# Every other group of score maxima copied to SBUF by ScalarE and folded there; last expert layer with four head buffers and transposes a head ahead

## Chip, cores and metric

One Trainium2 chip, one core. The metric is device time of one launch in microseconds (us). The kernel is written instruction by instruction with its own semaphores; what runs on each engine, and in which order, is what the code says.

## Reference, cut to what matters

A model of four layers over 128 tokens of width 256, each layer a cross attention to 12544 context rows of width 192, a self attention and a feed-forward part. Twelve parts run one after the other: l0x, l0a, l0f, l1x, ... l3f. The change touches l2x (cross attention with 16 heads of 64) and l3f (attention with experts for values and output).

```python
def _L2_xattn_ref(x, context, w_q, w_k, w_v, w_o, b_o):
    ...
    q = (x @ w_q).reshape(B, Sq, HEADS, DIM_HEAD).transpose(0, 2, 1, 3)
    k = (context @ w_k).reshape(B, Skv, HEADS, DIM_HEAD).transpose(0, 2, 1, 3)
    v = (context @ w_v).reshape(B, Skv, HEADS, DIM_HEAD).transpose(0, 2, 1, 3)
    sim = jnp.einsum('bhid,bhjd->bhij', q, k) * SCALE
    attn = jax.nn.softmax(sim, axis=-1)
    out = jnp.einsum('bhij,bhjd->bhid', attn, v)
    ...
def _L3_ffn_ref(...):          # H=16 heads, P=64, E=8 experts, K=2 of them used
    ...
        gv = _gate(x, Wsel_v)
        v = jnp.einsum('bsd,bhse,hedp->bhsp', x, gv, Wv)
        att = jax.nn.softmax(jnp.einsum('bhsp,bhtp->bhst', q, k) / np.sqrt(P), axis=-1)
        o = jnp.einsum('bhst,bhtp->bhsp', att, v)
        go = _gate(x, Wsel_o)
        return jnp.einsum('bhsp,bhse,hepd->bsd', o, go, Wo)
    ...
```

## The kernel before

**l2x, the maxima.** Before the softmax proper, one pass finds for each of the 16 heads and each of the 128 queries a maximum of the scores over all 12544 context rows (half precision is enough for it). The query and the key weights are multiplied first, into G1h (context channels 0 to 127) and G2b (the other 64 and a row for a constant). The context comes in 28 chunks of 448 columns: SyncE loads a chunk as c1 and c2 (two buffers each), ScalarE casts both to f16 (`cast`, L778 and L779), PE (`max_scores`) multiplies four groups of four heads, one PSUM bank per head, two matmuls each (L840 with 128 rows, L841 with 65). Groups alternate between banks 0 to 3 and 4 to 7. VectorE reduces each group, 128 x 4 x 448 straight from PSUM (`reduce`, L953), into newmax, and merges 16 maxima per chunk into runmax (`merge`, L944). PE waits for max_red_done before it writes a bank set again. After the last chunk the maxima go through a diagonal matrix into a row of the scores' product ("maxrow"), and the softmax pass over 98 tiles, twice, follows; it is not touched. In l0x and l3x the same kind of pass stands already in another form: sets of two heads with 64-row matmuls at L477, the even sets reduced by VectorE at L578, the odd ones copied to SBUF by ScalarE at L398 and folded by VectorE at L588, with the key and value projections (L205) between the sets on PE. At its end L619 folds 1792 f16 elements with 1792 others, and L620 reduces 1792.

**l3f.** SyncE loads per head the 8 experts' Wv (512 KB) into one of two buffers wst, in two DMAs (L2081) whose runs are 64 numbers long; PE multiplies the tokens with it (`values`, inside the helper at L205), VectorE multiplies by the gates (L2183) and sums over the experts (L2186). PSUM for this has two banks. Before it VectorE works out the gates (to 3059.8 us); after it come rotation, scores, softmax and head outputs o4. Then the same 16 heads again for the output: VectorE gates o4 into gv (L2221), PE transposes it (four times, L194), VectorE copies the transposes to gvT (L2226), PE multiplies by Wo (L2140) and adds all heads in one bank; Wo comes as Wv does (L2086). A load waits until the product that read its buffer is done.

The loops are hardware loops (`Fori`) with two chunks or heads in a body. `tile_slots(engine, total, unroll, (fn, lag), ...)` is an existing helper: for each slot s it calls each fn for s + lag, in the order given, so that (turned, 1), (out, 0) means: transposes of head s + 1, then product of head s.

## Time and profile before

| | us |
|---|---|
| median of 3 runs | 3232.45 (3230.01 to 3233.26) |
| the profiled execution | 3236.39 |
| its span | 3234.6 |
| PE, VectorE, ScalarE, GpSimd busy | 2508.6, 1717.2, 1536.8, 500.1 |
| VectorE's reductions at L953, 112 of them | 218.7 |
| granted PE clock over the span | 0.888 |

PE is busiest over the whole, but the stages differ, and the table's shares are averages over them. The span is followed from stage to stage: what counts in each is which wait ends last there. PE's busy time includes the time that a matmul takes to leave the array, so neighbours overlap. A reading of 1.00 for PEclk is 2.4 GHz, 0.5 is 1.2 GHz.

### The profile page before, as it was taken

What the parts mean: (1) busy time and instruction counts of PE and PEld (TensorE: products, weight loads), DVE (VectorE), ACT (ScalarE), POOL (GpSimd) and SP (SyncE); (2) the same over time, 40 slices, a digit from 0 to 9 for tenths busy, and PEclk for the clock granted to TensorE, in tenths of its full rate; (3) what the DMA queues carried; (4) which work ended last, traced back from release to release, by engine and by line L of the source; (5) the groups of instructions that cost most, each with busy time, mean ns of one, the idle gap of its engine ahead of it and who ended that gap; (6) DMA issues with size and microseconds to landing.
All of it is one profiled execution on the core that took longest, in us unless ns stands there. A gap on an engine that the chain in (4) does not pass through costs nothing.

```text
span 3234.6 us, 56767 instructions
## 1 busy us (share of the span) xinstructions
PE 2508.6 (78%) x21348; PEld 1570.5 (49%) x21348; DVE 1717.2 (53%) x2172; ACT 1536.8 (48%) x1927; POOL 500.1 (15%) x346
## 2 busy tenths in 40 slices
PE   5887996747887403887999999999954776999446
PEld 2333554633366302332777776777753332555225
DVE  6997674278733565998232222222335999000553
ACT  4886892034643000111666666666611776996000
POOL 1220000000000071000333333333301221000000
PEclk8998996689999555999999999999976998999778
DMA  4557882450000252111222222222203555775232
GB/s 158 177 182 174 203 206 67 146 200 28 0 1 0 90 168 73 43 43 43 68 71 70 73 66 70 73 70 70 62 5 127 163 174 151 146 149 136 41 76 93
DMA packets 197377, 319.79 MB, mean 99 GB/s; under 512 B 49132, under 2 KB 141192, under 8 KB 195992
## 3 DMA queue, kind: packets, MB, share of 16 engines
q1 hardware_dynamic: 192152, 301.54, 33.3%
q0 software_dynamic: 5120, 16.78, 1.8%
q8 instruction: 74, 1.21, 0.2%
q14 instruction: 31, 0.25, 0.0%
HBM read 265.14 MB, written 53.12 MB: 98 GB/s over the span
## 4 chain that ended last, share of the span: by engine, by line
PE 55%; DVE 26%; issue 10%; ACT 4%; POOL 2%; DMA 1%; DVEq 1%; SPq 0%; ACTq 0%; POOLq 0%
PE ps L205 26%; PE ps L876 12%; PE ps L523 5%; PE ps L514 5%; DVE big L578 4%; DVE newmax L953 4%; DVE big L588 3%; POOL big L1894 2%; PE ps L1461 2%; PE ps L194 1%; ACT big L431 1%; PE ps L1161 1%; PE ps L2140 1%; PE ps L477 1%; DVE big L640 1%
## 5 line engine op out<-in xcount | busy, mean ns | idle before, releaser
L205 PE MATMUL ps<-big 128*128 128x512 f16 (+6 forms) x3820 | 795.3, 351 | 69.3 <-POOL big L696 49.7
L205 PEld LDWEIGHTS ps<-big 128*128 128x128 f16 (+3 forms) x3820 | 373.3, 109 | 391.0 <-issue 124.2
L975 DVE TENSOR_TENSOR big<-big 128x1024 f16<-128x1024 f32 x196 | 240.1, 1225 | 587.8 <-ACT big L795 587.8
L876 PE MATMUL ps<-big 128*128 128x193 f16 x4704 | 424.3, 246 | 0.0
L431 ACT ACTIVATE big<-ps 128x1024 f32<-128x1024 f32 x392 | 400.4, 1024 | 43.1 <-PE ps L514 16.4
L876 PEld LDWEIGHTS ps<-big 128*128 128x128 f16 x4704 | 398.0, 97 | 46.8 <-DVE big L975 0.5
L999 POOL TENSOR_TENSOR big<-big 128x578 f16<-128x578 f32 x196 | 291.2, 1487 | 806.9 <-ACT big L801 806.9
L794 ACT ACTIVATE big<-ps 128x1024 f16<-128x1024 f32 x196 | 200.7, 1024 | 308.2 <-PE ps L205 308.2
L578 DVE TENSOR_REDUCE big<-ps 128x896 f32 (+1 forms) x224 | 242.8, 1084 | 15.8 <-PE ps L477 11.3
L523 PE MATMUL ps<-big 128*17 128x128 f32 x6272 | 247.1, 275 | 5.1 <-DVE big L640 1.4
L514 PE MATMUL ps<-big 98*128 98x256 f16 x1568 | 238.6, 275 | 2.7 <-ACT big L431 2.7
L398 ACT ACTIVATE big<-ps 128x896 f16<-128x896 f32 x224 | 205.1, 916 | 66.3 <-PE ps L477 35.4
L953 DVE TENSOR_REDUCE newmax<-ps 128x4 f32<-128x1792 f32 x112 | 218.7, 2011 | 4.1 <-PE ps L841 4.1
L795 ACT ACTIVATE big<-ps 128x1024 f32<-128x1024 f32 x196 | 199.6, 1018 | 0.0
L477 PE MATMUL ps<-big 64*128 64x448 f16 x896 | 134.3, 371 | 83.6 <-DVE big L578 71.7
L840 PE MATMUL ps<-big 128*128 128x448 f16 x448 | 161.0, 359 | 33.3 <-DVE newmax L953 27.1
L523 PEld LDWEIGHTS ps<-big 128*17 128x17 f32 x6272 | 137.7, 96 | 89.7 <-issue 71.1
L205 PE MATMUL ps<-big,weights_even 128*128 (+5 forms) x508 | 134.0, 381 | 51.3 <-ACT big L1309 20.6
L640 DVE TENSOR_SCALAR big<-big 128x1024 f32<-128x1024 f32 x196 | 133.4, 692 | 71.7 <-ACT big L431 71.7
L514 PEld LDWEIGHTS ps<-big 98*128 98x128 f16 x1568 | 121.8, 97 | 95.3 <-issue 81.6
L588 DVE TENSOR_TENSOR big<-big 128x896 f16<-128x896 f16 x224 | 163.3, 730 | 0.0
L841 PE MATMUL ps<-big 65*128 65x448 f16 x448 | 160.0, 357 | 0.0
(410 smaller groups left out, 2649.0 us busy)
## 6 DMA issues: line engine op xcount, KB each, us to landing
big<-in_ctx_tiles SPq DMA_DIRECT2D x196, 289.0 KB, 2.8
big<-keys_split SPq DMA_DIRECT2D x336, 112.0 KB
values<-big SPq DMA_DIRECT2D x28, 952.0 KB, 6.8
big<-values SPq DMA_DIRECT2D x56, 476.0 KB
keys_split<-big SPq DMA_DIRECT2D x56, 448.0 KB, 3.5
big<-in_ctxT SPq DMA_DIRECT2D x42, 448.0 KB, 6.8
big<-in_ctxR SPq DMA_DIRECT2D x42, 448.0 KB, 5.9
big<-in_l0f_w SPq DMA_DIRECT2D x16, 1024.0 KB, 7.6
```

The lines of the kernel that those rows point to most:

```text
L205: last = nc.tensor.matmul(out, a, b, start=(i == 0), stop=(i == len(pairs) - 1))
L398: nc.scalar.activation(heads(copies[:, q % 2, :], 2), ps[:, 2:4, 0:448], ACT.Copy, scale=1.0 / 16).then_inc(set_copied, 1)
L431: nc.scalar.activation(P16[:, k % PR, :], psf[:, k % 2 * 1024:k % 2 * 1024 + 1024], ACT.Exp).then_inc(p16_done, 1)
L514: last = nc.tensor.matmul(ps[:, k % 2 * 2 + k4 // 2, k4 % 2 * 256:k4 % 2 * 256 + 256], KS[0:98, u, k4, n], Qst[0:98, a:a + 256], start=Tru ...
L523: last = nc.tensor.matmul(ps[c:c + 17, 4 + half, j // 4 * 128:j // 4 * 128 + 128], VS[:, (half * BLOCKS + k // PER_BLOCK) % KEYS_RING, a:a ...
L578: nc.vector.tensor_reduce(maxes[:, bass.ds(b * 2 + q // 4, 1), 2 * (q % 4):2 * (q % 4) + 2].rearrange("p o h -> p (o h)"), ps[:, 0:2, 0:44 ...
L588: nc.vector.tensor_tensor(m, m, heads(copies[:, q % 2, :], 2), ALU.max).then_inc(set_folded, 1)
L794: nc.scalar.activation(Ph[:, u, :], src, ACT.Exp).then_inc(ph_done, 1)
L876: last = nc.tensor.matmul(ps[:, 4 + j // 2, j % 2 * 193:j % 2 * 193 + 193], part[:, u, j * 128:j * 128 + 128], src[:, 384:577], start=Fals ...
L953: nc.vector.tensor_reduce(newmax[:, u, 4 * g:4 * g + 4], ps[:, 4 * (g % 2):4 * (g % 2) + 4, 0:CHUNK], AX, ALU.max).then_inc(max_red_done, 1)
L975: nc.vector.tensor_tensor(Pl[:, u, :], P[:, u, :], Ph[:, u, :], ALU.subtract).then_inc(lo_done, 1)
L999: nc.gpsimd.tensor_tensor(parts[:, r, 1, :], packed[:, r, :], parts[:, r, 0, :], ALU.subtract).then_inc(tile_lo, 1)
```

## The change

Maxima: the odd groups (banks 4 to 7) are no longer reduced from PSUM. ScalarE copies such a group to SBUF as f16 (`copy`, two buffers copies4), and VectorE folds it into most4, elementwise maxima of f16, one group later (`fold`); after the last chunk two reductions of most4 give these heads' maxima. The even groups are reduced as before. ScalarE's cast of a chunk now stands behind the two copies of the chunk two before it. The second part of the product has 64 rows: Gr holds the weights of channels 128 to 191 twice, in rows 0 to 63 and 64 to 127, c2 comes from ctxR, which holds the context channels twice as well, and head j uses the half j % 2. The constant's row is not used. Within a group the four matmuls with G1h go first, then the four with Gr.

Last expert layer: the host lays Wv and Wo out so that a head is one block of 128 rows of 4 KB, loaded by one DMA; there are four buffers instead of two, and Wo's first loads start as the last value products free theirs. In the output pass the transposes of a head are issued ahead of the product of the head before, on PE, and on VectorE its gating ahead of the copy of the head before. The buffers of the layer that follow wst in SBUF move up.

```diff
@@ -714,13 +714,16 @@
-G2b = area(8192, 2048, dt=F16, rows=65)
+Gr = area(8192, 2048, dt=F16)
...
-c2 = area(14208, 2, CHUNK, rows=65)
+c2 = area(14208, 2, CHUNK)
...
-c2b = area(15552, 2, CHUNK, dt=F16, rows=65)
+c2b = area(15552, 2, CHUNK, dt=F16)
+copies4 = area(16000, 2 * 4 * CHUNK, dt=F16).rearrange("p (s j n) -> p s j n", s=2, j=4)
+most4 = area(17792, 2 * 4 * CHUNK, dt=F16).rearrange("p (s j n) -> p s j n", s=2, j=4)
+copied, folded = sem("max_scores_copied"), sem("max_scores_folded")
@@ -739,7 +742,7 @@
-        sp.dma_start(c2[:, u, :], ctx_chunk(1, m)).then_inc(chunk_in[u], 16)
+        sp.dma_start(c2[:, u, :], d["ctxR"][:, bass.ds(m * CHUNK, CHUNK)]).then_inc(chunk_in[u], 16)
     for u in range(2):
...
     with sp.Fori(1, CHUNKS // 2) as i:
@@ -777,11 +780,28 @@
+    def copy(m, s):
+        act.wait_ge(max_mm_done, m * 4 + (2 * s + 2))
+        if not isinstance(m, int) or m:
+            act.wait_ge(folded, m * 2 + (s - 1))
+        nc.scalar.activation(copies4[:, s, :, :], ps[:, 4:8, 0:CHUNK], ACT.Copy).then_inc(copied, 1)
+    def chunk(m, u, ahead):
+        for s in range(2):
+            copy(m, s)
+        if ahead:
+            cast(m + 2, u, False)
     for u in range(2):
...
-    with act.Fori(1, CHUNKS // 2) as i:
+    for u in range(2):
+        chunk(u, u, True)
+    with act.Fori(1, CHUNKS // 2 - 1) as i:
         for u in range(2):
-            cast(i * 2 + u, u, False)
+            chunk(i * 2 + u, u, True)
+    for u in range(2):
+        chunk(CHUNKS - 2 + u, u, False)
@@ -827,19 +847,21 @@
-    S.eng.wait_ge(*S.at("dve", "G2b"))
+    S.eng.wait_ge(*S.at("dve", "Gr"))
...
     def max_scores(m, u, first):
...
-                pe.wait_ge(max_red_done, m * 4 + (g - 1))
+                pe.wait_ge(copied if g % 2 else max_red_done, m * 2 + g // 2)
...
-                out = ps[:, 4 * (g % 2) + j, 0:CHUNK]
-                nc.tensor.matmul(out, G1h[:, h * 128:h * 128 + 128], c1b[:, u, :], start=True, stop=False)
-                last = nc.tensor.matmul(out, G2b[:, h * 128:h * 128 + 128], c2b[:, u, :],
-                                        start=False, stop=True)
+                nc.tensor.matmul(ps[:, 4 * (g % 2) + j, 0:CHUNK], G1h[:, h * 128:h * 128 + 128], c1b[:, u, :],
+                                 start=True, stop=False)
+            for j in range(4):
+                h, r = 4 * g + j, slice(j % 2 * 64, j % 2 * 64 + 64)
+                last = nc.tensor.matmul(ps[:, 4 * (g % 2) + j, 0:CHUNK], Gr[r, h * 128:h * 128 + 128],
+                                        c2b[r, u, :], start=False, stop=True)
@@ -932,34 +954,49 @@
-    S.link(nc.vector.tensor_tensor(G3[64:128, :], psf[64:128, 2048:4096], G3[64:128, :], ALU.subtract))
-    S.link(nc.vector.tensor_copy(G2b, G2[0:65, :]), "G2b")
+    S.link(nc.vector.tensor_copy(Gr, G3))
+    S.link(nc.vector.tensor_tensor(G3[64:128, :], psf[64:128, 2048:4096], G3[64:128, :], ALU.subtract), "Gr")
...
+    S.link(nc.vector.memset(newmax[:, :, :], -3.0e38))
+    S.link(nc.vector.memset(most4, -60000.0))
...
     def merge(m, u):
...
-        dve.wait_ge(max_red_done, m * 4 + 4)
+        dve.wait_ge(max_red_done, m * 2 + 2)
...
+    def fold(m, s):
+        dve.wait_ge(copied, m * 2 + (s + 1))
+        if not isinstance(m, int) or m:
+            dve.wait_ge(folded, m * 2 + (s - 1))
+        nc.vector.tensor_tensor(most4[:, s, :, :], most4[:, s, :, :], copies4[:, s, :, :], ALU.max
+                                ).then_inc(folded, 1)
     def reduce(m, u):
...
-        for g in range(4):
-            if g == 1 and (not isinstance(m, int) or m):
+        for s in range(2):
+            dve.wait_ge(max_mm_done, m * 4 + (2 * s + 1))
+            nc.vector.tensor_reduce(newmax[:, u, 8 * s:8 * s + 4], ps[:, 0:4, 0:CHUNK], AX, ALU.max
+                                    ).then_inc(max_red_done, 1)
+            if s == 0 and (not isinstance(m, int) or m):
...
-            dve.wait_ge(max_mm_done, m * 4 + g + 1)
-            nc.vector.tensor_reduce(newmax[:, u, 4 * g:4 * g + 4],
-                                    ps[:, 4 * (g % 2):4 * (g % 2) + 4, 0:CHUNK], AX, ALU.max
-                                    ).then_inc(max_red_done, 1)
+            if s or not isinstance(m, int) or m:
+                fold(m - 1 + s, 1 - s)
     for u in range(2):
...
     with dve.Fori(1, CHUNKS // 2) as i:
         for u in range(2):
...
+    fold(CHUNKS - 1, 1)
...
+    dve.wait_ge(folded, 2 * CHUNKS)
+    for s in range(2):
+        S.link(nc.vector.tensor_reduce(runmax[:, 8 * s + 4:8 * s + 8], most4[:, s, :, :], AX, ALU.max))
@@ -2049,13 +2086,14 @@
-wst = area(16640, 2, 1024)
...
-head_in = [sem(f"head_weights_loaded{i}") for i in range(2)]
+HEADS_IN = 4
+wst = area(16640, HEADS_IN, 1024)
...
+head_in = [sem(f"head_weights_loaded{i}") for i in range(HEADS_IN)]
@@ -2071,26 +2109,16 @@
         def load(h, u, first):
...
-                sp.wait_ge(done, h - 1)
+                sp.wait_ge(done, h - (HEADS_IN - 1))
...
-                sp.wait_ge(hv_done, 16)
-            src = d[table][bass.ds(h, 1), :, :, :]
-            if ph == 0:
-                for c in range(2):
-                    sp.dma_start(wst[:, u, c * 512:c * 512 + 512].rearrange("p (e n) -> p e n", e=8),
-                                 src[:, :, c * 128:c * 128 + 128, :].rearrange("o e p n -> p (o e) n")
-                                 ).then_inc(head_in[u], 16)
-            else:
-                for c in range(2):
-                    sp.dma_start(wst[:, u, c * 512:c * 512 + 512].rearrange("p (k n) -> p k n", k=2),
-                                 src[:, c * 4:c * 4 + 4, :, :].rearrange("o (k e) q n -> (e q) (o k) n", e=2)
-                                 ).then_inc(head_in[u], 16)
-        load(0, 0, True)
-        load(1, 1, True)
-        with sp.Fori(1, 8) as i:
-            load(i * 2, 0, False)
-            load(i * 2 + 1, 1, False)
+                sp.wait_ge(hv_done, 16 - HEADS_IN + 1 + u)
+            sp.dma_start(wst[:, u, :], d[table][bass.ds(h, 1), :, :].rearrange("o p n -> (o p) n")
+                         ).then_inc(head_in[u], 16)
+        for u in range(HEADS_IN):
+            load(u, u, True)
+        with sp.Fori(1, 16 // HEADS_IN) as i:
+            for u in range(HEADS_IN):
+                load(i * HEADS_IN + u, u, False)
...
 def l3f_pe(S):
@@ -2102,16 +2130,16 @@
     def values(h, u):
-        pe.wait_ge(head_in[u], (h - u) * 16 + 32)
-        mm(ps[:, 6 + u, :], [(xnT[:, c, :], wst[:, u, c * 512:c * 512 + 512]) for c in range(2)]
+        pe.wait_ge(head_in[u], (h - u) * (16 // HEADS_IN) + 16)
+        if not isinstance(h, int) or h > 1:
+            pe.wait_ge(hv_mul, h - 1)
+        mm(ps[:, 6 + u % 2, :], [(xnT[:, c, :], wst[:, u, c * 512:c * 512 + 512]) for c in range(2)]
...
-    values(0, 0)
-    values(1, 1)
-    with pe.Fori(1, 8) as i:
-        pe.wait_ge(hv_mul, i * 2 - 1)
-        values(i * 2, 0)
-        pe.wait_ge(hv_mul, i * 2)
-        values(i * 2 + 1, 1)
+    for u in range(HEADS_IN):
+        values(u, u)
+    with pe.Fori(1, 16 // HEADS_IN) as i:
+        for u in range(HEADS_IN):
+            values(i * HEADS_IN + u, u)
@@ -2131,21 +2159,21 @@
-    def out(h, u, stop=False):
+    def turned(h, u):
...
-        transposes(ps[:, 2 + u, :], gv[:, u, :], 4).then_inc(ho_T, 1)
+        if not isinstance(h, int) or h > 1:
+            pe.wait_ge(ho_copy, h - 1)
+        transposes(ps[:, 2 + u % 2, :], gv[:, u % 2, :], 4).then_inc(ho_T, 1)
+    def out(h, u):
...
-        pe.wait_ge(head_in[u], (h - u) * 16 + 32 + 256)
+        pe.wait_ge(head_in[u], (h - u) * (16 // HEADS_IN) + 16 + 256 // HEADS_IN)
...
-            last = nc.tensor.matmul(ps[:, 4, 0:256], gvT[:, u, k * 128:k * 128 + 128],
-                                    wst[:, u, k * 256:k * 256 + 256], start=False, stop=stop and k == 3,
+            last = nc.tensor.matmul(ps[:, 4, 0:256], gvT[:, u % 2, k * 128:k * 128 + 128],
+                                    wst[:, u, k * 256:k * 256 + 256], start=False, stop=False,
...
-    with pe.Fori(0, 7) as i:
-        out(i * 2, 0)
-        out(i * 2 + 1, 1)
-    out(14, 0)
-    out(15, 1, True)
+    tile_slots(pe, 16, HEADS_IN, (turned, 1), (out, 0))
@@ -2215,20 +2243,18 @@
-    def out(h, u, first):
-        if not first:
+    def gated(h, k):
+        if not isinstance(h, int) or h > 1:
...
-        nc.vector.tensor_tensor(heads(gv[:, u, :], 8), bc(o4[:, bass.ds(h * 64, 64)], 1, 8),
-                                bc(gs[:, bass.ds(128 + h * 8, 8)], 2, 64), ALU.mult).then_inc(ho_mul, 1)
+        nc.vector.tensor_tensor(heads(gv[:, k % 2, :], 8), bc(o4[:, bass.ds(h * 64, 64)], 1, 8),
+                                bc(gs[:, bass.ds(h * 8 + 128, 8)], 2, 64), ALU.mult).then_inc(ho_mul, 1)
+    def out(h, k):
...
-        if not first:
+        if not isinstance(h, int) or h > 1:
...
-        nc.vector.tensor_copy(gvT[:, u, :], ps[:, 2 + u, :]).then_inc(ho_copy, 1)
-    out(0, 0, True)
-    out(1, 1, True)
-    with dve.Fori(1, 8) as i:
-        out(i * 2, 0, False)
-        out(i * 2 + 1, 1, False)
+        nc.vector.tensor_copy(gvT[:, k % 2, :], ps[:, 2 + k % 2, :]).then_inc(ho_copy, 1)
+    tile_slots(dve, 16, HEADS_IN, (gated, 1), (out, 0))
@@ -2524,7 +2550,11 @@
-       l1f_keys=np.concatenate([np.asarray(a["L1_ffn_key_in"]), np.asarray(a["L1_ffn_key_out"])], axis=1), l3f_Wv=a["L3_ffn_Wv"], l3f_Wo=a["L3_ffn_Wo"])
+       l1f_keys=np.concatenate([np.asarray(a["L1_ffn_key_in"]), np.asarray(a["L1_ffn_key_out"])], axis=1), 
+       l3f_Wv=np.ascontiguousarray(np.asarray(a["L3_ffn_Wv"]).reshape(16, 8, 2, 128, 64).transpose(0, 3, 2, 1, 4)
+                                   ).reshape(16, 128, 1024),
+       l3f_Wo=np.ascontiguousarray(np.asarray(a["L3_ffn_Wo"]).reshape(16, 4, 2, 64, 256).transpose(0, 2, 3, 1, 4)
+                                   ).reshape(16, 128, 1024))
```

## Rows read from the trace of the kernel before

**Rows 1.** The page, chain that ended last: shares of the span by line.

```profile
PE ps L205 26%; PE ps L876 12%; PE ps L523 5%; PE ps L514 5%; DVE big L578 4%; DVE newmax L953 4%; DVE big L588 3%; POOL big L1894 2%; PE ps L1461 2%; PE ps L194 1%; ACT big L431 1%; PE ps L1161 1%; PE ps L2140 1%; PE ps L477 1%; DVE big L640 1%
```

**Rows 2.** Windows of l2x's maxima, l0x, l3x, l3x's last blocks, l3f; columns on top.

```profile
core 0: us, PE busy (x) PEld busy (x) DVE busy (x) ACT busy (x) POOL busy (x), PEclk, DMA share, GB/s
1330.00:1375.00 45.00, 39.34 (x187) 16.15 (x184) 45.00 (x30) 6.25 (x12) 0.00 (x0) 1.00 0.15 46
130.00:170.00 40.00, 34.36 (x226) 14.57 (x225) 39.63 (x54) 35.27 (x55) 10.10 (x5) 1.00 0.65 211
2640.00:2680.00 40.00, 32.46 (x204) 13.44 (x202) 38.53 (x48) 30.70 (x44) 8.19 (x4) 0.96 0.57 178
2720.00:2740.00 20.00, 7.46 (x41) 1.84 (x41) 19.15 (x24) 8.81 (x11) 0.00 (x0) 0.65 0.76 183
3080.00:3120.00 40.00, 20.71 (x48) 9.42 (x48) 21.92 (x27) 0.00 (x0) 0.00 (x0) 0.87 0.55 123
```

**Rows 3.** Timeline of the maxima: start us, us, engine, line, operation [idle before, releaser].

```profile
1342.26 7.81 DVE L953 TENSOR_REDUCE newmax<-ps 128x4 f32<-128x1792 f32 x4
1342.31 0.10 PEld L840 LDWEIGHTS ps<-big 128*128 128x128 f16 x1 [0.67 <-DVE newmax L953]
...
1343.66 0.35 PE L841 MATMUL ps<-big 65*128 65x448 f16 x1
...
1346.07 0.58 ACT L778 ACTIVATE big<-big 128x448 f16<-128x448 f32 x1 [6.77 <-PE ps L841]
...
1349.98 0.16 DVE L944 TENSOR_TENSOR runmax<-runmax,newmax 128x16 f32<-128x16 f32 x1
```

**Rows 4.** Timelines of l0x and of the end of l3x's maxima.

```profile
200.11 1.27 PE L205 MATMUL ps<-big 128*128 128x256 f16 x10
201.32 0.55 PE L477 MATMUL ps<-big 64*128 64x448 f16 x4
201.80 1.27 PE L205 MATMUL ps<-big 128*128 128x256 f16 x10
...
2730.81 0.92 ACT L398 ACTIVATE big<-ps 128x896 f16<-128x896 f32 x1 [0.83 <-PE ps L477]
...
2736.12 1.09 DVE L619 TENSOR_TENSOR big<-big 128x1792 f16<-128x1792 f16 x1
...
2737.25 2.02 DVE L620 TENSOR_REDUCE mhl<-big 128x8 f16<-128x1792 f16 x1
```

**Rows 5.** Timeline at the head of l2x's maxima; the group of a fill.

```profile
1287.86 1.22 DVE L936 CAST big<-big 65x2048 f16<-65x2048 f32 x1
...
1292.43 2.02 DVE L953 TENSOR_REDUCE newmax<-ps 128x4 f32<-128x1792 f32 x1 [3.21 <-PE ps L841]
...
L573 DVE MEMSET big<- 128x3584 f16 x2 | 6.1, 3045 | 1.6 <-DVE big L572 1.6
```

**Rows 6.** Timeline of l3f's values.

```profile
3064.32 0.69 DVE L2183 TENSOR_TENSOR big<-ps,big 128x512 f32<-128x512 f32 x1 [1.13 <-PE ps L205]
...
3066.12 0.68 DVE L2183 TENSOR_TENSOR big<-ps,big 128x512 f32<-128x512 f32 x1
...
3068.82 1.98 PE L205 MATMUL ps<-big,xnT 128*128 128x512 f32 x4 [2.95 <-DMA big<-in_l3f_Wv]
...
3107.92 1.01 DVE L2186 TENSOR_REDUCE big<-big 128x512 f32 x1 [0.15 <-DVE big L2183]
```

**Rows 7.** DMA issues: tile, queue, count, KB each, median us from issue to landing.

```profile
big<-in_l3f_Wv SPq DMA_DIRECT2D x32, 256.0 KB, 3.7
...
weights_odd<-in_w_l3f SPq DMA_DIRECT2D x1, 4996.0 KB, 15.5
```

**Rows 8.** Timeline of l3f's output pass.

```profile
3159.57 1.59 PEld L2140 LDWEIGHTS ps<-big 128*128 128x128 f32 x8 [1.18 <-DVE big L2226]
...
3161.18 0.58 PEld L194 LDWEIGHTS ps<-consts,big 128*128 128x128 f32 x4
...
3166.07 1.59 PEld L2140 LDWEIGHTS ps<-big 128*128 128x128 f32 x8 [1.02 <-DVE big L2226]
...
3205.86 1.96 PE L2140 MATMUL ps<-big 128*128 128x256 f32 x8 [1.65 <-DMA big<-in_l3f_Wo]
```

10 lines of the change are left out of this document (5 added, 5 removed).

## The prediction

> **What bounds the kernel now.** The profiled execution took 3236.4 us (span 3234.6 us), 3.9 us above the median of 3232.45 us; the sum is made against this execution and then taken from the median. I read the page first, then the windows, then the timelines. The chain that ended last lies on PE for most of the span, but 4% of it are VectorE's maxima at L953, and 1% the output products at L2140 [rows 1]: these lie in the two stretches that the change touches, the first about 1289 to 1512 us. In its windows VectorE is busy 45.00 of 45.00 us and PE 39.34 us, at full granted clock [rows 2]. In its timeline four reductions of four heads each run back to back in 7.81 us, then the next 16-head merge comes: one chunk is 7.81 us, 28 chunks are 218.7 us [rows 3]. PE's eight matmuls for a group start 0.193 us apart (1342.31 to 1343.66, seven gaps) and then PE waits for VectorE [rows 3]. So VectorE is the bound and PE hides behind it, one group ahead.
>
> The second stretch is the last layer's 16 heads, twice. In the values pass, products wait for weights (releaser: the DMA of in_l3f_Wv), and a pair of heads takes about 6.5 us (14 heads from 3064.32 to 3108.93 are 3.2 us each); where weights are there, two heads are 1.80 us apart on VectorE (3064.32, 3066.12) [rows 6]. The pass ends at 3108.93 us. In the output pass two heads take 6.50 us (3159.57 to 3166.07), and PE's weight loads, the densest PE row there, fill only 1.59 + 0.58 = 2.17 us of each 3.25 us: the rest is the wait for VectorE's copy of the transposes [rows 8].
>
> **Part 1, the maxima.** Removed: every second VectorE reduction of PSUM (two of 2.01 us per chunk). Added per chunk: two ScalarE copies of 1792 elements, two VectorE folds of 1792 f16 elements; the second halves of the products become 64-row matmuls in pairs on two row groups. VectorE's new work per chunk: 2 x 2.01 + 2 x 1.09 (the same shape stands in the l3x stage as L619) + 0.16 (merge) = 6.36 us [rows 3, 4]. But a bank set is now refilled only after its one reader is done, so the bound is a loop: reduction, PE's even group, reduction. Its terms:
> - reduction 2.01 us, and 0.06 us to PE's start [rows 3, 4];
> - four full matmuls, the last starting 3 x 0.193 = 0.58 us after the first [rows 3];
> - the step to the 64-row pairs. In the l0x stage the first pair of matmuls starts at 201.32 after ten 256-column matmuls in 200.11 to 201.38, and the 128-row work follows the last pair (201.51) at 201.80: 0.29 us where 0.19 is the spacing, so 0.10 us for a switch [rows 4]. I take 0.19 + 0.11 = 0.30;
> - the second pair 0.19 later and its end 0.36 later (four such matmuls span 0.55 us) [rows 4]; VectorE starts 0.01 later.
>
> That is 2.01 + 0.06 + 0.58 + 0.30 + 0.19 + 0.36 + 0.01 = 3.51 us for two groups, 7.02 us per chunk against 7.81. VectorE has 1.50 us between two reductions; a merge and a fold take 0.16 + 1.09 and some 0.1 of gaps, and the fold waits for nothing, being one group late: hidden, with 0.15 us to spare. If that cover were gone, each 0.1 us too much would cost 56 x 0.1 = 5.6 us. ScalarE: the odd group starts on PE 1.43 us into the loop and ends 2.85 us into it, the copy takes at most twice the 0.92 us of 896 elements [rows 4], 1.84 us, so the banks are free at 4.73 us; PE wants them at 3.51 + 1.43 = 4.94 us: hidden by 0.2 us. The two casts (0.58 us for one, 1.2 for both [rows 3]) now queue behind the second copy and are over at 5.9, before the next copy can start at 6.4; PE needs them a chunk later; SyncE's loads wait for these casts, two chunks ahead (14 us). The second load of a chunk grows from 114 to 224 KB on SyncE's queue; DMA share there is 0.15 [rows 2], so it is costed at nothing.
>
> The Trainium skill ("TensorEngine Tiling (Array Packing)", Key Properties) says that changing the tiling mode drains the array; the 0.10 us a switch [rows 4] agrees with that. Without a switch cost the loop would be 3.40 us, and the gain 6 us larger.
>
> Ends of the stage. Ahead: the copy for Gr replaces a cast of 1.22 us [rows 5]; f16 to f16 is at most that, and as 1792 elements with two f16 sources take 1.09 us [rows 4], one source may take half: 0 to -0.6, taken -0.5. The fill of most4 has 3584 f16 elements: 3.05 us in the one row of that size, with 0.8 us idle behind it [rows 5], so 3.9 us. It runs beside PE's first group, which at half clock is ready about 2.7 us after Gr: first reduction at about 1292.7 instead of 1292.43 [rows 5]. The first loop, partly at half clock, takes some 0.6 us more. Behind: 55 loops later, at 1292.7 + 4.1 + 54 x 3.51 = 1486.3, the last reduction starts; it ends at 1488.3; fold, merge and last fold end at 1490.7 (three steps of 1.09, 0.16, 1.09 and gaps), and the two new reductions of SBUF, 2.02 us each [rows 4], at 1494.9. Before, merge ended at 1512.3. Gain 17.4 us. Off that I take 1.4 us for dips of the clock: l3x's similar stretch had 0.96 at 32.46 of 40 us busy where l0x had 1.00 at 34.36 [rows 2]; at 0.96, 8% of the time is at half clock and the loop there costs about a third more, some 5 us at worst. **Part 1: -16 us, from -7 (clock 0.96, copy or fold on the path by 0.1 us) to -24 (no switch cost).**
>
> **Part 2, values pass.** Per head one DMA of 512 KB in 4 KB rows replaces two of 256 KB in 256-byte rows; four buffers instead of two. VectorE reaches head 2 at 3064.32 as now, because the gates (until 3059.8) and PE's first products at half clock come first; heads 2 to 5 are then on chip. A load of 4996 KB landed in 15.5 us [rows 7], at most 3.1 ns per KB, 1.6 us per head of streaming, under the 1.80 us that VectorE needs; with two buffers turned to four, a load has some 5 us to land, and the 256 KB ones land in 3.7 [rows 7]. So VectorE's 1.80 us sets the pace, with 0.03 for loop turns: 3064.32 + 13 x 1.83 + 1.8 = 3089.9 us instead of 3108.93 [rows 6]: **-19 us**. What is late next is VectorE, with PE (four matmuls 0.43 us apart, 1.71 us) right behind. Bounds: by the current DMA rate. If a head still took 2.3 us of transfer (from 3080 to 3120 the DMA engines moved 123 GB/s at a share of 0.55, so 224 GB/s while busy [rows 2]), ten heads from 3066 on would end at about 3094: -14. If PE's clock rises earlier by a head, -20.
>
> **Output pass.** The transposes of head h+1 are issued ahead of the products of head h, so VectorE's gate and copy (0.69 + 0.69 us) lie under PE's 2.17 us. From head 1's product (3159.57) to head 15's (3205.86) are 46.3 us; 14 x 2.17 = 30.4 takes their place [rows 8]: -15.9. Head 1's product starts about 0.9 earlier (its copy is no longer waited for, a further transpose set is). **-16.8 us**, from -12 (0.3 us a head of wait left over) to -18. SyncE issues one DMA per head where it issued two; the Wo loads of heads 0 to 3 start as the last value products free buffers, 40 us before use. Each later load has 4 x 2.17 us less one product to land.
>
> Sum: -16 - 19 - 16.8 = -51.8 us. 3232.45 - 51.8 = 3180.6; this execution would come to 3184.6.
>
> **Rivals.**
> (a) The clock falls in the maxima stage and the change loses. PE's array would stream 12 x 0.187 us (448 columns at 2.4 GHz) of 3.51, where it streams 16 of 3.9, and rests before every even group. For it: the last l3x blocks, where PE has only such pairs between reductions, run at 0.65, and PE is busy 7.46 of 20 us [rows 2]. Against: when the clock is low, two groups need 2 x (6 x 0.386 + 0.1) = 4.8 us of PE, which then never rests, and l0x has clock 1.00 at a like load: 226 matmuls in 40 us, 87 to a block (32 and 20 of 448 columns, 35 of 256), are a block in 15.4 us, of which 52 x 0.187 + 35 x 0.107 = 13.5 us would stream one by one and 10.5 with the 32 in pairs: 68%, against 64% here. If it stayed low, 56 loops of 4.85 us are 272 us, so part 1 would be +60 and the total +24: 3256. The total crosses zero when about 70% of the loops are at half clock. The Trainium skill ("TensorE: Matmul & The Clock Gate", A second HAM failure mode) has such an oscillation where PE rests briefly between groups while it cycles PSUM banks; before the change the rests are 1.95 - 8 x 0.193 = 0.4 us a group and the clock is 1.00 [rows 2, 3], so no row of this stage speaks on longer ones. By this mechanism at a third of the loops, part 1 would be +9 instead of -16: 3206. Chance of the full fall 5%, of the partial one 8%.
> (b) The loads of the last layer remain the bound at 225 GB/s: values -14, output at 2.3 us a head -14: 3188. 12%.
> (c) VectorE becomes the bound in the maxima: with fold late or its sequencer slow by 0.3 us per loop the gain of part 1 is nothing: 3197. The row of 1.09 us and the 0.15 us of room speak against. 10%.
> (d) The overlap in the output pass does not happen (the order of gate and copy on VectorE keeps the round trip): 3197. 5%.
> (e) The forecast, 3172 to 3188 us: 60%.
>
> The 80% range: 3168 to 3200 us; below it lies only an unforeseen gain, above it (a). Chances, with 0.2% (6.5 us) as about what a measurement can tell: faster 0.94, same 0.01, slower 0.05.
>
> **What would show it.** In the changed profile: reductions at the maxima 3.5 us apart and 56 of them; folds of 1.09 us; the stage over by about 1495; clock at 0.95 or more there. Heads in the values pass 1.8 us apart with no DMA as releaser; heads in the output pass 2.2 us apart with PE's idle near zero. Wrong if the reductions wait for the folds, if granted clock in the stage is under 0.9, or if DMA still releases the products.

## The result, and the profile after

The changed kernel takes **3176.02 us** (median of four runs, 3173.45 to 3178.74) where the kernel before takes 3231.23 us (four runs, 3228.37 to 3233.26). The ratio is 0.983, with a 95% interval of 0.9814 to 0.9846: 55.2 us less. The profiled execution took 3173.45 us, its span is 3171.7 us; against the profiled one of before that is 62.9 us of span. By stretches of the two traces (a layer is taken from VectorE's copy of its transposed input, L189, to its last addition, L214):

| stretch | before, us | after, us | difference |
|---|---|---|---|
| ahead of the wide cross attention (unchanged code) | 1249.5 | 1238.8 | -10.8 |
| l2x (wide cross attention) | 1140.7 | 1121.6 | -19.0 |
| between (unchanged) | | | +0.1 |
| l3f (last expert layer) | 197.7 | 164.4 | -33.3 |

The two changed stages give -52.3 us, near the -55.2 us of the medians. The 10.8 us ahead of them are in code that is the same in both (1243.3 and 1240.9 us in the first two experiments below); the kernel before alone, in the runs beside the experiments, ranged from 3224.0 to 3246.6 us. So this part is a difference between executions, and no step below uses it.

The page of the kernel after: the line of busy times (engine, busy us, share of the span, instructions), and the chain that ended last. Where [rows 1] had 4% for the maxima on VectorE (L953), 3% are left (L983), and PE's products there (L859, L863) have come in with 2% and 1%: VectorE and PE now take turns.

```profile
PE 2455.7 (77%) x21348; PEld 1530.6 (48%) x21348; DVE 1674.6 (53%) x2176; ACT 1626.3 (51%) x1983; POOL 496.7 (16%) x346
...
PE ps L205 26%; PE ps L898 12%; PE ps L523 5%; PE ps L514 5%; DVE big L578 4%; DVE newmax L983 3%; DVE big L588 3%; PE ps L859 2%; PE ps L1498 2%; POOL big L1931 2%; PE ps L194 1%; ACT big L431 1%; PE ps L1198 1%; PE ps L863 1%; PE ps L2172 1%
```

Windows of the kernel after, the first in the maxima, the second in the output pass (columns as in [rows 2]):

```profile
1330.00:1375.00 45.00, 35.10 (x205) 10.68 (x204) 38.79 (x32) 27.04 (x28) 0.00 (x0) 1.00 0.20 62
...
3112.00:3142.00 30.00, 30.00 (x166) 26.48 (x165) 15.77 (x25) 0.00 (x0) 0.00 (x0) 1.00 0.69 207
```

In the maxima no engine is full any more: VectorE 38.79 of 45 us where it had 45.00 [rows 2], PE 35.10, ScalarE 27.04, at full granted clock. In the output pass PE has no gap at all, and the DMA engines move 207 GB/s.

Timeline of the kernel after in the maxima, one loop and the start of the next (columns as in [rows 3]):

```profile
1341.26 2.02 DVE L983 TENSOR_REDUCE newmax<-ps 128x4 f32<-128x1792 f32 x1 [0.43 <-PE ps L863]
...
1342.61 1.66 ACT L789 ACTIVATE big<-ps 128x1792 f16<-128x1792 f32 x1 [1.79 <-PE ps L863]
1343.20 1.08 DVE L975 TENSOR_TENSOR big<-big 128x1792 f16<-128x1792 f16 x1
...
1343.34 0.93 PE L859 MATMUL ps<-big 128*128 128x448 f16 x4 [0.78 <-DVE newmax L983]
...
1344.21 0.55 PE L863 MATMUL ps<-big 64*128 64x448 f16 x4
...
1344.80 2.02 DVE L983 TENSOR_REDUCE newmax<-ps 128x4 f32<-128x1792 f32 x1 [0.52 <-PE ps L863]
```

The loop can be read off: the reduction ends at 1343.28; 0.06 us later PE begins the even group; 0.87 us later the 64-row pairs begin; they span 0.55 us; 0.04 us behind their end VectorE reduces again. That is 2.02 + 0.06 + 0.87 + 0.55 + 0.04 = 3.54 us. The fold (1343.20) waits for nothing and is over 0.5 us before VectorE is wanted. The 56 reductions start from 1280.4 to 1475.8 us: 195.4 us for 55 gaps, 3.55 us each with the first two (4.09 and 3.67 us, at half clock in part), 3.54 without.

Timeline of the kernel after at the end of the maxima:

```profile
1475.78 2.03 DVE L983 TENSOR_REDUCE newmax<-ps 128x4 f32<-128x1792 f32 x1 [0.43 <-PE ps L863]
...
1478.72 0.17 DVE L968 TENSOR_TENSOR runmax<-runmax,newmax 128x16 f32<-128x16 f32 x1
...
1479.44 3.94 POOL L1036 TENSOR_TENSOR big<-big 128x578 f16<-128x578 f32 x3 [242.06 <-ACT big L821]
...
1480.02 4.07 DVE L999 TENSOR_REDUCE runmax<-big 128x4 f32<-128x1792 f16 x2
1484.12 2.29 DVE L1000 TENSOR_TENSOR big<-consts,runmax 128x2048 f32<-128x2048 f32 x1
1486.47 6.03 PE L205 MATMUL ps<-big,consts 128*66 128x512 f32 x8 [9.38 <-DVE big L1000]
```

The same end in the kernel before:

```profile
1510.85 3.61 POOL L999 TENSOR_TENSOR big<-big 128x578 f16<-128x578 f32 x3 [262.71 <-ACT big L801]
...
1512.18 1.14 DVE L944 TENSOR_TENSOR runmax<-runmax,newmax 128x16 f32<-128x16 f32 x1
...
1513.35 3.25 DVE L963 TENSOR_TENSOR big<-consts,runmax 128x2048 f32<-128x2048 f32 x1
1516.66 3.68 PE L205 MATMUL ps<-big,consts 128*66 128x512 f32 x4 [6.61 <-DVE big L963]
```

From the last reduction's start to the product of the maxima it is 10.7 us now (1475.78 to 1486.47) and was 6.5 (1510.1, the start of the last of 112, to 1516.66): the two reductions of SBUF cost 4.07 us, but the merge takes 0.17 us in place of 1.14, and the product with the identity behind it 2.29 in place of 3.25. Before, both lay beside GpSimd's first splits; now GpSimd works while VectorE reduces f16, which is not slowed (4.07 us for two, where one alone took 2.02 [rows 4]).

Timeline of the kernel after in l3f's values pass, and its DMA issues (tile, queue, count, KB each, median us to landing):

```profile
3034.65 0.69 DVE L2211 TENSOR_TENSOR big<-ps,big 128x512 f32<-128x512 f32 x1 [1.13 <-PE ps L205]
...
3036.46 0.68 DVE L2211 TENSOR_TENSOR big<-ps,big 128x512 f32<-128x512 f32 x1
...
3038.57 0.69 DVE L2211 TENSOR_TENSOR big<-ps,big 128x512 f32<-128x512 f32 x1 [0.24 <-DVE big L2214]
...
3044.89 14.45 PE L205 MATMUL ps<-big,xnT 128*128 128x512 f32 x32 [1.53 <-DMA big<-in_l3f_Wv]
...
3061.33 1.01 DVE L2214 TENSOR_REDUCE big<-big 128x512 f32 x1 [0.15 <-DVE big L2211]
```

```profile
big<-in_l3f_Wv SPq DMA_DIRECT2D x16, 512.0 KB, 4.7
big<-in_l3f_Wo SPq DMA_DIRECT2D x16, 512.0 KB, 4.4
```

From head 2's gating (3034.65) to the end of the last sum are 27.7 us, where they were 44.6 ([rows 6]: 3064.32 to 3108.93). DMA is a releaser once, for 1.53 us, and no longer at every pair. In the output pass the heads' loads of weights now follow each other without an idle time:

```profile
3117.07 1.60 PEld L2172 LDWEIGHTS ps<-big 128*128 128x128 f32 x8
3118.69 0.57 PEld L194 LDWEIGHTS ps<-consts,big 128*128 128x128 f32 x4
3119.23 1.60 PEld L2172 LDWEIGHTS ps<-big 128*128 128x128 f32 x8
```

A head takes 2.16 us (3117.07 to 3119.23) where [rows 8] had 3.25. From the pass's first product to the sum behind it there are 37.7 us (3104.8 to 3142.5), and there were 56.6 (3151.2 to 3207.9).

### The profile page after: what moved, and what is told of

It is laid out like the page before. It is cut to its first block, busy times and chain, and to the rows that moved or that the text cites. A ratio compares the mean times of both kernels' runs of the same rounds, so it can differ in the third digit from the quotient of the medians.

```text
span 3171.7 us, 56781 instructions
## 1 busy us (share of the span) xinstructions
PE 2455.7 (77%) x21348; PEld 1530.6 (48%) x21348; DVE 1674.6 (53%) x2176; ACT 1626.3 (51%) x1983; POOL 496.7 (16%) x346
## 4 chain that ended last, share of the span: by engine, by line
PE 58%; DVE 26%; issue 8%; ACT 4%; POOL 2%; DMA 1%; DVEq 1%; ACTq 0%; POOLq 0%; SPq 0%
PE ps L205 26%; PE ps L898 12%; PE ps L523 5%; PE ps L514 5%; DVE big L578 4%; DVE newmax L983 3%; DVE big L588 3%; PE ps L859 2%; PE ps L1498 2%; POOL big L1931 2%; PE ps L194 1%; ACT big L431 1%; PE ps L1198 1%; PE ps L863 1%; PE ps L2172 1%
## 5 line engine op out<-in xcount | busy, mean ns | idle before, releaser
L431 ACT ACTIVATE big<-ps 128x1024 f32<-128x1024 f32 x392 | 400.7, 1024 | 42.8 <-PE ps L514 15.8
L814 ACT ACTIVATE big<-ps 128x1024 f16<-128x1024 f32 x196 | 200.8, 1024 | 308.0 <-PE ps L205 308.0
L194 PE MATMUL ps<-consts,xn 128*128 128x128 f32 x24 | 8.0, 434 | 188.4 <-DVE xn L176 188.4
L821 ACT ACTIVATE big<-big 128x578 f16<-128x578 f32 x196 | 133.9, 685 | 21.5 <-PE ps L898 0.3
L859 PE MATMUL ps<-big 128*128 128x448 f16 x448 | 106.3, 360 | 48.5 <-DVE newmax L983 42.5
```

The costliest lines, as they stand in the source:

```text
L431: nc.scalar.activation(P16[:, k % PR, :], psf[:, k % 2 * 1024:k % 2 * 1024 + 1024], ACT.Exp).then_inc(p16_done, 1)
L814: nc.scalar.activation(Ph[:, u, :], src, ACT.Exp).then_inc(ph_done, 1)
```

## The experiments

### One part at a time

The first kernel has the maxima of before and the last layer of after; the second has it the other way round.

```diff
# layer only
-Gr = area(8192, 2048, dt=F16)
+G2b = area(8192, 2048, dt=F16, rows=65)
...
# maxima only
-wst = area(16640, HEADS_IN, 1024)
+wst = area(16640, 2, 1024)
...
```

> Only the last expert layer is changed, the maxima are as before. If the two parts are independent and their stages tell where the time went: the layer is 33 to 36 us shorter (values 17, output 19, less or more of a couple of us for the clock in the last feed-forward product), so about 3231 - 34 = 3197 us. Rival, the gain of 55 us is more than the stages hold and a part comes from the rest of the kernel (such as a different start of later layers): then this run and the one with the maxima alone add up to less than the whole, by some 10 us.

> Only the maxima of l2x are changed, the last layer is as before. Theory: the stage is a loop of one reduction (2.03 us) and one burst of PE (1.5 us) per two groups, 3.54 us, at full clock: 17 to 19 us off, about 3213 us. Rival, the clock or the copies make it no faster: 3231 us, with reductions 3.9 us apart or granted clock under 0.9.

The layer alone took 3194.18 us (four runs, 3190.58 to 3202.08), the maxima alone 3215.99 us (seven runs, 3207.59 to 3225.73); the kernel before took 3232.28 beside them (ten runs). That is -38.1 (ratio 0.9874, 0.9834 to 0.9913) and -16.3 us (0.9945, 0.992 to 0.997), together -54.4 against the -55.2 of the whole. The intervals reach some 13 and 8 us to each side, so the medians alone would not settle that. The traces do: the first kernel's values pass (29.8 us from its first to its last sum, 30.5 in the changed kernel) and the second kernel's maxima (195.4 us in both) are those of the changed kernel. The row of each:

```profile
L2177 DVE TENSOR_REDUCE big<-big x16: 1010/1031/1033, 3052.9 to 3082.7; 128x512 f32 x14, 128x64 f32<-128x512 f32 x2
```

```profile
L983 DVE TENSOR_REDUCE newmax<-ps x56: 2024/2025/2026, 1282.6 to 1478.0; 128x4 f32<-128x1792 f32 x56
```

With the layer alone l3f takes 164.2 us (164.4 in the changed kernel, 197.7 before); with the maxima alone l2x takes 1121.8 us (1121.6 and 1140.7). The parts add up and neither feeds on the other. The stage that a kernel leaves as it was differs from the one before by -1.5 us (l2x, 1139.2) and +3.0 us (l3f, 200.8). That is how far single executions of the same stage can differ, and the terms of one or two microseconds below have to be read with it.

### What carries the clock, and what the pairs are worth

This is about rival (a), the one that would have made the change lose. The first kernel leaves the sum as it is, but takes all 64-row matmuls from rows 0 to 63, so that none of them can run beside its neighbour.

```diff
-h, r = 4 * g + j, slice(j % 2 * 64, j % 2 * 64 + 64)
+h, r = 4 * g + j, slice(0, 64)
```

> The changed kernel, but all 64-row matmuls of the maxima use rows 0 to 63, so no two of them run side by side. Theory (PE's burst is in the loop): four single matmuls instead of two pairs, 2 x 0.193 = 0.39 us more per loop: reductions 3.93 us apart, 56 x 0.39 = 22 us slower than the changed kernel, about 3198 us. Rival, VectorE's own work (6.36 us a chunk) bounds the stage: PE's two bursts of 1.5 to 1.7 us fit under it, no change, 3176 us.

It took **3337.07 us** (3332.6 to 3343.19), ratio 1.0316 (1.0276 to 1.0356): neither theory had this. Windows and timeline of this kernel:

```profile
1330.00:1375.00 45.00, 45.00 (x114) 12.05 (x112) 21.50 (x18) 15.29 (x16) 0.00 (x0) 0.50 0.13 41
1476.00:1550.00 74.00, 74.00 (x186) 19.79 (x184) 34.27 (x28) 25.53 (x24) 0.00 (x0) 0.50 0.10 31
```

```profile
1402.69 1.68 PE L859 MATMUL ps<-big 128*128 128x448 f16 x4
...
1402.80 2.02 DVE L983 TENSOR_REDUCE newmax<-ps 128x4 f32<-128x1792 f32 x1 [3.32 <-PE ps L863]
...
1404.30 1.67 PE L863 MATMUL ps<-big 64*128 64x448 f16 x4
```

PE is busy without a gap and is granted 0.50 (1.2 GHz) from the first loop to the last (1281.5 to 1634.2 us, 6.41 us a loop). The windows at the head of the stage, of the changed kernel and then of this one, show where they part:

```profile
1250.00:1280.00 30.00, 19.22 (x60) 11.92 (x60) 11.16 (x9) 5.73 (x6) 0.00 (x0) 0.68 0.10 31
1280.00:1284.00 4.00, 2.12 (x13) 0.56 (x12) 2.38 (x2) 1.66 (x1) 0.00 (x0) 0.88 0.00 0
1284.00:1288.00 4.00, 4.00 (x20) 0.98 (x16) 3.12 (x2) 1.19 (x1) 0.00 (x0) 0.69 0.00 0
1288.00:1292.00 4.00, 3.24 (x20) 1.05 (x19) 3.41 (x4) 3.07 (x4) 0.00 (x0) 1.00 0.34 100
```

```profile
1250.00:1280.00 30.00, 18.12 (x55) 11.74 (x56) 11.05 (x12) 5.73 (x6) 0.00 (x0) 0.67 0.10 31
1280.00:1284.00 4.00, 4.00 (x11) 0.99 (x10) 3.48 (x2) 0.09 (x1) 0.00 (x0) 0.50 0.00 0
```

Both come to the stage at a clock of 0.67 or 0.68, and their first group is multiplied at half clock (four full matmuls take 1.65 us in both). The changed kernel is up during its second group (0.88), falls once more after PE has rested 1.9 us for the first reduction (0.69), and is at full clock from 1288 us on; this one never is. VectorE waits 3.3 us for each even group. So the clock can stay down in this stage, and here a PE that never rests does not bring it up. The Trainium skill ("TensorE: Matmul & The Clock Gate", What's actually happening) says that activity releases the throttle. Activity as the profile's busy time counts it did not do so here for 350 us.

Two kernels separate the stream from its state. One uses all 128 rows for each second product, with halved weights, since rows 64 to 127 repeat rows 0 to 63; the other takes the pairs in the first two chunks and rows 0 to 63 alone behind them (calls shortened).

```diff
# full rows
-matmul(ps[...], Gr[r, h * 128:h * 128 + 128], c2b[r, u, :], ...)
+matmul(ps[...], Gr[:, h * 128:h * 128 + 128], c2b[:, u, :], ...)
...
-S.link(nc.vector.tensor_copy(Gr, G3))
+S.link(nc.vector.tensor_scalar(Gr, G3, 0.5, None, ALU.mult))
...
# one row group later
-r = slice(j % 2 * 64, j % 2 * 64 + 64)
+r = slice(j % 2 * 64, j % 2 * 64 + 64) if isinstance(m, int) else slice(0, 64)
```

> The changed kernel, but the second half of each product in the maxima is a matmul with all 128 rows: both copies of the context rows, with weights halved, so the same sum. No pairs, no change between 64 and 128 rows. It separates what the one-row-group run mixed. If that run was slow because its matmuls stood one by one: PE's burst of eight is 7 x 0.193 + 0.36 us and the loop 2.03 + 0.06 + 1.35 + 0.36 + 0.01 = 3.81 us at granted clock 1.00, 56 x 0.27 = 15 us slower than the changed kernel, about 3191 us. If it was slow only because the clock stayed at half: that needs the 64-row matmuls, so here the clock is 1.00. If eight single matmuls in a row keep the clock low whatever their rows: 0.50 in the stage, 6.0 us or more a loop, about 3315 us.

> As the run with one row group, but the first two chunks (8 groups, about 14 us) use the pairs as the changed kernel does, so the clock is up before the single 64-row matmuls begin. If that run's clock of 0.50 was only a start that never rose: it stays at 1.00, reductions are 2.03 + 1.52 + 0.39 = 3.93 us apart and the kernel takes about 3198 us. If full-time work with half the rows does not count as enough activity at full clock either: it falls to 0.50 soon after chunk 2, 6.4 us per loop, about 3325 us. By my own claim ahead of the result (a PE that never rests brings the clock up) neither run should stay low.

Full rows took 3194.3 us (3186.91 to 3206.65; before 3229.52 beside it; ratio 0.989, 0.9854 to 0.9926), at clock 1.00, with the loop at (1495.7 - 1286.3) / 55 = 3.807 us:

```profile
1330.00:1375.00 45.00, 37.98 (x191) 17.80 (x192) 36.10 (x31) 25.33 (x24) 0.00 (x0) 1.00 0.20 61
```

Against 3.54 us the pairs are worth 0.27 us a loop, some 15 us of the stage; the medians differ by 18. The kernel with one row group from the third chunk on took 3195.02 us in its one run, and its clock stays at 1.00, in a stretch where the same instructions were granted 0.50 above:

```profile
1300.00:1400.00 100.00, 89.74 (x410) 31.08 (x409) 78.76 (x65) 54.19 (x50) 0.00 (x0) 1.00 0.19 60
```

Its loop is (1498.4 - 1284.5) / 55 = 3.889 us, the first four with pairs; 3.91 behind them. The same stream therefore held at either level: up where it began up, down where it began down (one run of the first, four of the second, from 3332.6 to 3343.19 us). Why pairs or full rows bring the clock up from the half and single 64-row matmuls do not stays open; only that it is so was shown.

### The terms of the loop

Two more switches between full and 64-row matmuls per group, nothing else (`full(j)` and `rows64(j)` stand for the two matmul calls of head j):

```diff
-for j in range(4): full(j)
-for j in range(4): rows64(j)
+for k in range(2):
+    for j in (2 * k, 2 * k + 1): full(j)
+    for j in (2 * k, 2 * k + 1): rows64(j)
```

> The changed kernel, but each group of the maxima is multiplied as two halves: two full matmuls, one 64-row pair, two full matmuls, one pair. Two more changes between full and 64-row matmuls per group, nothing else. Theory: each costs 0.10 to 0.11 us and lies in the loop: 0.21 us per loop, reductions 3.75 us apart, 56 x 0.21 = 12 us slower, about 3188 us. Rival, a change is free inside a stream of matmuls and only the semaphore waits made it look so: no change, 3176 us.

3185.05 us (3184.11 to 3195.67), ratio 0.9842 (0.9806 to 0.9877). The row of its reductions (duration min/median/max, first and last start):

```profile
L984 DVE TENSOR_REDUCE newmax<-ps x56: 2023/2024/2026, 1292.0 to 1499.2; 128x4 f32<-128x1792 f32 x56
```

The loop is 207.2 / 55 = 3.767 us, 0.22 more than 3.55 for two more switches: 0.11 us each.

The fold, halved and doubled (the halved one leaves out the second half of each context chunk for the heads whose maxima are folded):

```diff
# half
-tensor_tensor(most4[:, s, :, :], most4[:, s, :, :], copies4[:, s, :, :], ALU.max)
+tensor_tensor(most4[:, s, :, 0:224], most4[:, s, :, 0:224], copies4[:, s, :, 0:224], ALU.max)
...
# twice
+tensor_tensor(most4[:, s, :, :], most4[:, s, :, :], copies4[:, s, :, :], ALU.max).then_inc(refolded, 1)
+dve.wait_ge(refolded, m * 2 + (s + 1))
```

> The changed kernel, but a fold takes only half of the columns (224 of 448 per head; the maxima of these heads then leave out half of the context). Theory: the fold lies in VectorE's gap of 1.5 us between reductions, so 0.47 us less per fold changes nothing: reductions stay 3.54 us apart, 3176 us. Rival, VectorE's sum of work bounds: 56 x 0.47 = 26 us faster.

> The changed kernel, but each fold is done twice in a row. Theory: VectorE then needs 2.03 + 1.08 + 1.08 + 0.08 + gaps of 0.1 = 4.37 us per two groups, more than the loop of 3.54: reductions 4.4 us apart, 56 x 0.85 = 47 us slower, about 3223 us. If the loop could hide it (PE and ScalarE far ahead), nothing changes.

One run each: 3178.25 and 3211.06 us. The reductions of the half fold, and then those of the double fold:

```profile
L983 DVE TENSOR_REDUCE newmax<-ps x56: 2023/2024/2026, 1288.2 to 1482.9; 128x4 f32<-128x1792 f32 x56
```

```profile
L987 DVE TENSOR_REDUCE newmax<-ps x56: 2014/2016/2024, 1283.7 to 1509.3; 128x4 f32<-128x1792 f32 x56
```

Half the fold leaves the loop at 194.7 / 55 = 3.54 us: the fold costs nothing. Twice the fold makes it 4.10 us with VectorE busy 44.62 of 45 us; I had expected 4.37, since I added idle times that vanish once its instructions stand back to back. The second fold adds 1.08 us of work and 0.56 us of time, so the cover is about 0.5 us a loop, where the prediction gave 0.15.

### What the last layer's gain hangs on

Two head buffers in place of four, with the new layout; and the order of before in the output pass (a head's gate and transposes right ahead of its own products), with four buffers:

```diff
# two buffers
-HEADS_IN = 4
+HEADS_IN = 2
...
# not ahead
-tile_slots(pe, 16, HEADS_IN, (turned, 1), (out, 0))
+tile_slots(pe, 16, HEADS_IN, (turned, 0), (out, 0))
-tile_slots(dve, 16, HEADS_IN, (gated, 1), (out, 0))
+tile_slots(dve, 16, HEADS_IN, (gated, 0), (out, 0))
```

> The changed kernel with two head buffers instead of four, one DMA per head in 4 KB rows as in the changed one. It tells layout and depth apart. Theory (the wait is the way of one load, 3.5 to 4.7 us from issue to landing, and depth hides it): a pair of heads in the values pass takes about 6 us again, and the output pass about 3 us a head instead of 2.17: 14 + 12 = 26 us slower than the changed kernel, about 3202 us. Rival, the 256-byte rows were the cost and the layout alone brings the gain: 3176 to 3180 us.

> The changed kernel, but in the output pass transposes and gating stand in the old order, not a head ahead; four buffers and the new layout stay. Theory: the round trip transposes, copy, product comes back, 3.2 us per head instead of 2.17: 15 x 1.05 = 16 us slower, about 3192 us; the loads are then hidden without it. Rival, the old output pass was held by its loads: then the four buffers alone bring 2.2 to 2.5 us a head and this is at most 4 us slower.

Two buffers: 3202.44 us (3202.13 to 3202.53; before 3230.03 beside it, nine runs), ratio 0.9912 (0.9885 to 0.9938). The row of the sums in its values pass, and one of its output pass:

```profile
L2214 DVE TENSOR_REDUCE big<-big x16: 1010/1027/1039, 3036.7 to 3079.5; 128x512 f32 x14, 128x64 f32<-128x512 f32 x2
```

```profile
3145.88 2.00 PE L2172 MATMUL ps<-big 128*128 128x256 f32 x8 [0.88 <-DMA big<-in_l3f_Wo]
```

The values pass takes 42.8 us from its first to its last sum; it was 47.4 before and is 30.5 after. So the new layout, with one DMA a head, gives 4.6 us, the two further buffers 12.3, in this order; four buffers with the old layout were not run. In the output pass (49.2 us from its first product to the sum, against 37.7) DMA is a releaser again. A block takes 3.6 us by the median to land here, and with two buffers there is one head of work (1.8 us of VectorE in the values pass, 2.17 us of PE in the output pass) to cover that.

Not ahead: 3195.67 us (3193.33 to 3196.29), ratio 0.9889 (0.9862 to 0.9915). Its output pass takes 55.5 us, 3.2 us a head, and what PE's weights wait for is VectorE's copy, as before:

```profile
3145.82 1.59 PEld L2172 LDWEIGHTS ps<-big 128*128 128x128 f32 x8 [1.01 <-DVE big L2256]
...
3149.03 0.94 PEld L2172 LDWEIGHTS ps<-big 128*128 128x128 f32 x5 [1.02 <-DVE big L2256]
```

So the order a head ahead is worth 55.5 - 37.7 = 17.8 us, nearly all of the output pass's gain, and it needs the four buffers to keep it.

### Two versions that go further

In the loop VectorE waits while PE refills four banks. If the even group is multiplied and reduced in two halves, each with its own signal, PE can refill the first two banks while VectorE reads the others (the matmuls of a half, and the other engines' counts of max_mm_done, go with it):

```diff
-                    if not (first and g < 2):
-                        pe.wait_ge(copied if g % 2 else max_red_done, m * 2 + g // 2)
...
+                    if g % 2 and not (first and g < 2):
+                        pe.wait_ge(copied, m * 2 + g // 2)
+                    for js in ((0, 1), (2, 3)) if g % 2 == 0 else ((0, 1, 2, 3),):
+                        if g % 2 == 0 and not (first and g < 2):
+                            pe.wait_ge(max_red_done, m * 4 + (g + js[0] // 2 - 1))
...
+                    for k in range(2):
+                        dve.wait_ge(max_mm_done, m * 6 + (3 * s + k + 1))
+                        nc.vector.tensor_reduce(newmax[:, u, 8 * s + 2 * k:8 * s + 2 * k + 2],
+                                                ps[:, 2 * k:2 * k + 2, 0:CHUNK], AX, ALU.max
+                                                ).then_inc(max_red_done, 1)
```

> The changed kernel, but an even group is multiplied and reduced as two halves of two heads, each with its own signal: PE may refill the first two banks while VectorE reads the other two. Theory: PE's burst leaves the loop; VectorE's work becomes the bound, 2 x 1.08 + 1.08 + 0.08 + gaps = 3.35 to 3.4 us per two groups instead of 3.54: 8 to 10 us faster than the changed kernel, about 3167 us. Rival, the two more changes between full and 64-row matmuls (0.1 us each) and the second reduction's start-up eat it: 3176 us or more.

3161.41 us (3156.76 to 3165.78), ratio 0.978 (0.9754 to 0.9807). Its window and its reductions:

```profile
1330.00:1375.00 45.00, 41.65 (x224) 11.78 (x224) 43.77 (x50) 29.77 (x29) 0.00 (x0) 1.00 0.23 71
```

```profile
L987 DVE TENSOR_REDUCE newmax<-ps x112: 1078/1084/1094, 1288.8 to 1465.2; 128x2 f32<-128x896 f32 x112
```

The stretch of the reductions is 176.4 us against 195.4, and VectorE is the bound again with 43.77 of 45 us. I had expected 3.35 to 3.4 us a loop and 3167 us; the loop is 3.19 us ((176.4 - 1.0) / 55, as the last start is that of a second half). The two halves span 2.09 us where I had put 2.16, and I had added gaps where neighbours on VectorE, back to back, overlap by 0.08 us. With it, and with the values pass waiting for the sum of two heads back at each head and not once for a pair:

```diff
-dve.wait_ge(hv_sum, i * 2)
-values(i * 2, 0)
-values(i * 2 + 1, 1)
+for u in range(2):
+    dve.wait_ge(hv_sum, i * 2 + (u - 1))
+    values(i * 2 + u, u)
```

> The changed kernel with half reductions in the maxima, and in the values pass of the last layer a wait per head for the sum two heads back instead of a wait per pair for the last sum. Half reductions: 3.19 us per two groups as measured in their run, 15 us less. The pair wait shows as 0.24 us of idle in each of 7 loop turns: 1.7 us less. Together about 3160 us; if PE (1.71 us of products a head plus waits) takes over at once, 3161 us.

```profile
L2219 DVE TENSOR_REDUCE big<-big x16: 1010/1030/1036, 3013.1 to 3040.9; 128x512 f32 x14, 128x64 f32<-128x512 f32 x2
```

**3157.48 us** (five runs, 3151.0 to 3165.49), ratio 0.978 (0.9755 to 0.9805). The values pass takes 27.8 us from first to last sum, 1.78 us a head; with the half reductions alone it took 29.7 (3019.3 to 3049.0), so the wait at each pair is worth 1.9 us. The other 0.8 us to the 30.5 of the changed kernel go with its wait for a DMA, which this execution has not. This kernel is 18.5 us below the changed one by the medians and the fastest of the study; that its second edit adds to the total was seen in the trace of the pass and not by the medians, which lie 3.9 us apart in ranges of 9 and 14 us.

## Why the prediction came out as it did

The prediction was 3180.6 us in a range of 3168 to 3200; it was 3176.0. Step by step:

- **The loop of the maxima held.** 3.51 us were forecast term by term, 3.54 are there. The 0.03 us lie in the small terms: the reduction takes 2.025 us after a rest, not 2.01, and VectorE starts 0.04 us behind the last product, not 0.01. Over 55 gaps, with first loops of 4.09 and 3.67, this is +1.8 us. The switch of 0.11 us is confirmed by the kernel with two halves.
- **Head of the stage: the changed part held.** +0.3 us was forecast for the first reduction, and from VectorE's last copy ahead of the changed instructions (L933 at 1283.21, L955 at 1270.86) to it there are 9.2 us before and 9.5 after. The copy for Gr takes 0.69 us where the cast took 1.22. Counted from the stage's start it comes 1.3 us earlier (41.6 for 42.9 us), but the 1.6 us between lie in the unchanged products ahead, and the layer-only kernel, with the maxima of before, has its first reduction at 41.6 us too. That is a difference between executions.
- **Tail of the stage: mis-sized by 2.2 us.** The sum had some 6.4 us more behind the last reduction, it is 4.2. It took the last merge of before at the 0.16 us of [rows 3], where it took 1.14, and the product with the identity as unchanged, and did not ask what they lay beside: with GpSimd's splits now under the f16 reductions, 0.97 and 0.96 us vanish. The Trainium skill ("SBUF — State Buffer", SBUF: two separate sides) has VectorE's operations of two SBUF inputs and GpSimd's that read SBUF exclude each other for a whole instruction. The rows agree: each of the two loses about 1 us beside GpSimd instructions of 1.2 to 1.3 us, and the reduction of one input loses nothing.
- **The 1.4 us for dips of the clock were not needed**: 1.00 from 1288 us on, though PE rests 0.78 us ahead of every even group. The maxima came to -19.0 us for a forecast of -16, and 1.6 of these 3.0 us are the luck of the execution.
- **Values pass: mis-sized by 2.1 us**, -16.9 for -19. The pace is 1.95 us a head and not 1.83: VectorE waits 0.24 us at each pair for its own sum (1.9 us over the pass, by the last experiment), and PE once 1.53 us for the DMA of head 8, of which 0.8 reach the end. I took 0.03 us for the turn of the loop and did not look for a wait written inside it.
- **Output pass: mis-sized by 2.1 us the other way**, -18.9 for -16.8. The pace of 2.17 us a head is as forecast. But head 1's product starts 5.9 us into the pass where it started 8.3 (3110.68 - 3104.80 and 3159.57 - 3151.22), 2.5 us earlier for the 0.9 that were forecast: the first head, in part at half clock, takes 2.74 us where it took 3.78, and its copy and transposes are no longer waited for. The last head has no transposes ahead of it, which gives the other 0.5.
- **Behind it +2.4 us** that no step had: the last feed-forward products fall on other stretches of half clock (32 of them in 6.24 us for 5.49, then 16 in 5.41 for 3.72). This is not chance alone: the 16 take 5.35 to 5.41 us in nine of the ten traces with the new output pass and four buffers, and 3.72 in the other four.

-51.8 was forecast for the two stages and -52.3 is there, but by errors of both signs: +1.8, -1.6 (between executions), -2.2, -1.4, +2.1, -2.1 and +2.4 us, with 0.5 from smaller ones. That they cancel is luck: the total is better than its terms.

**One argument was wrong, and it carried a chance.** Against rival (a) I had said that at half clock PE would never rest and the clock would so come up again. The kernel with one row group shows PE at 45.00 of 45.00 us and 0.50 for a whole stage. The other argument, the comparison with l0x's load, points the right way, but it says nothing of a stage that begins at half clock. The one row of before on that is this stage itself:

```profile
1292.12 0.58 PE L840 MATMUL ps<-big 128*128 128x448 f16 x1
...
1295.96 0.35 PE L841 MATMUL ps<-big 65*128 65x448 f16 x1
```

There the products began at half clock (0.58 us for one) and came up at about 1295.5 us, but as a stream without 64-row matmuls. The changed kernel comes up with its pairs, and so does the version with full rows; a version with single 64-row matmuls, otherwise the same, loses 105 us against the kernel before. The risk was real, one index away from the change.

Rival (b), DMA still the bound, is out with four buffers (one wait of 1.53 us) and true with two. Rival (c), VectorE the bound of the maxima, is out: half a fold changes nothing. Rival (d) is out: 2.16 us a head and PE 30.00 of 30.00 us busy.
